# Query, key and value experts on the fp32 rows and weights as loaded, in place of three products of high and low parts

**Trace summary.** One profiled execution on the slowest core, in us unless ns is written; L12 is line 12 of the kernel. 1 busy time (PEld: TensorE's weight loads), 2 busy tenths in 40 slices (PEclk: granted clock), 3 DMA queues, 4 the chain that ended last, 5 costly groups with the idle time before them and its releaser, 6 DMA issues.

```text
span 2066.0 us, 40455 instructions
## 1 busy us (share of the span) xinstructions
PE 1995.0 (97%) x15011; PEld 1588.1 (77%) x15011; DVE 1493.5 (72%) x1568; ACT 1063.7 (51%) x1266; POOL 45.8 (2%) x31
## 2 busy tenths in 40 slices
PE   5999999999999999999999999999999999995888
PEld 4887778777787778777787778777787778772876
DVE  5677777777777777777777777777777777768766
ACT  2455555555555555555555555555555555554551
POOL 8000000000000000000000000000000000000000
PEclk8999999999999999999999999999999999997889
DMA  4554444544445444454454444544445445436120
GB/s 154 124 128 113 119 100 106 132 111 110 103 112 132 103 108 114 112 126 101 101 130 112 118 100 107 132 110 110 105 112 132 102 107 116 112 87 262 70 104 10
DMA packets 111654, 234.74 MB, mean 114 GB/s; under 512 B 20065, under 2 KB 21761, under 8 KB 104321
## 3 DMA queue, kind: packets, MB, share of 16 engines
q1 hardware_dynamic: 111618, 234.29, 45.5%
HBM read 77.95 MB, written 0.54 MB: 38 GB/s over the span
## 4 chain that ended last, share of the span: by engine, by line
PE 95%; DVE 3%; ACT 1%; DMA 1%; issue 0%; SPq 0%; ACTq 0%; DVEq 0%
PE ps L563 26%; PE ps L566 26%; PE ps L593 19%; PE ps L605 17%; PE ps L782 2%; PE ps L838 2%; PE ps L760 1%; DVE early_r L1095 1%; DMA arena<-in_wq 1%; PE ps L870 1%; PE ps L554 0%; DVE arena L1116 0%; DVE early L1159 0%; ACT arena_r L962 0%; PE ps L859 0%
## 5 line engine op out<-in xcount | busy, mean ns | idle before, releaser
L1116 DVE TENSOR_TENSOR arena<-arena 128x1024 f32<-128x1024 f32 x392 | 480.3, 1225 | 388.4 <-ACT arena L899 367.7
L899 ACT ACTIVATE arena<-ps 128x1024 f32<-128x1024 f32 x392 | 380.8, 1024 | 468.6 <-PE ps L593 387.7
L1116 DVE TENSOR_TENSOR arena<-arena,probs_high 128x1024 f32<-128x1024 f32 x392 | 480.0, 1225 | 57.3 <-ACT probs_high L899 32.4
L593 PEld LDWEIGHTS ps<-q_stack,k_stack 97*128 97x128 f32 x3136 | 421.3, 190 | 66.4 <-issue 41.2
L593 PE MATMUL ps<-q_stack,k_stack 97*128 97x256 f32 x3136 | 450.4, 286 | 0.8 <-ACT arena L899 0.8
L899 ACT ACTIVATE probs_high<-ps 128x1024 f32<-128x1024 f32 x392 | 379.8, 1023 | 115.1 <-DVE arena L1116 79.0
L566 PE MATMUL ps<-ctx_high,w_split 128*128 128x512 f32 x1568 | 394.5, 394 | 0.6 <-DVE k_split L1101 0.6
L563 PE MATMUL ps<-w_split,ctx_high 128*128 128x512 f32 x1568 | 392.8, 392 | 0.0
L566 PEld LDWEIGHTS ps<-ctx_high,w_split 128*128 128x128 f32 x1568 | 283.1, 190 | 51.8 <-DVE k_split L1101 0.8
L563 PEld LDWEIGHTS ps<-w_split,ctx_high 128*128 128x128 f32 x1568 | 281.7, 189 | 50.6
L906 ACT ACTIVATE k_split<-ps,small 128x512 fp32r<-128x512 f32 x196 | 134.9, 688 | 262.9 <-PE ps L566 262.9
(11 more groups left out here) (211 smaller groups left out, 770.9 us busy)
## 6 DMA issues: line engine op xcount, KB each, us to landing
k_stack<-k_split SPq DMA_DIRECT2D x1176, 128.0 KB, 2.5
staging<-in_ctx SPq DMA_DIRECT2D x49, 1024.0 KB, 5.6
wup<-in_wup SPq DMA_DIRECT2D x1, 4096.0 KB, 15.1
wgate<-in_wgate SPq DMA_DIRECT2D x1, 4096.0 KB, 13.8
wdown<-in_wdown SPq DMA_DIRECT2D x1, 4096.0 KB, 25.0
wup<-in_wproj SPq DMA_DIRECT2D x2, 2048.0 KB, 10.2
wgate<-in_wproj SPq DMA_DIRECT2D x1, 2048.0 KB, 8.0
oproj<-in_oproj SPq DMA_DIRECT2D x1, 2048.0 KB, 13.4
```

The lines of the kernel that those rows point to most:

```text
L593: mm = pe.matmul(ps[:, 2 * (s % 2) + j // 2, (j % 2) * T:(j % 2 + 1) * T], stk[0:STACK, HG * g + j, kt * P:(kt + 1) * P], q_stk[0:STACK, H ...
L899: act.activation(probs(s), ps[:, 2 * (s % 2):2 * (s % 2) + 2, :], ACT.Exp, scale=SCALE).then_inc(exp_done, 1)
L1116: v.tensor_tensor(acc[:, HG * g:HG * (g + 1), :], acc[:, HG * g:HG * (g + 1), :], probs(s), ALU.add).then_inc(summed, 1)
```

**Starting point.**

| what | value |
|---|---|
| time before, median of 3 runs | 2068.64 us (2067.62 to 2071.47) |
| the profiled execution: its time / its span | 2067.7 us / 2066.0 us |
| TensorE matmul (PE) busy | 1995.0 us, 97% |
| TensorE weight load (PEld) busy | 1588.1 us, 77% |
| VectorE (DVE) busy | 1493.5 us, 72% |
| ScalarE (ACT) busy | 1063.7 us, 51% |
| chain that ended last, by engine | PE 95%, DVE 3%, ACT 1%, DMA 1% |
| matmuls of the changed line L838 | 144, the first at 2005.1 us, the last at 2040.8 us |
| L554 (query projection at the start, plain fp32): products in the code / recorded matmuls | 16 / 32, of 256 columns each |

**Computes.**

```python
def _L0_ffn_ref(hidden_states, sim_matrix, gates, q_proj, k_proj, v_proj, o_proj):
    ...
    rw = _gating(hidden_states, sim_matrix, gates)
    q = jnp.einsum('bte,bted->btd', rw, jnp.einsum('btc,ecd->bted', hidden_states, q_proj))
    k = jnp.einsum('bte,bted->btd', rw, jnp.einsum('btc,ecd->bted', hidden_states, k_proj))
    v = jnp.einsum('bte,bted->btd', rw, jnp.einsum('btc,ecd->bted', hidden_states, v_proj))
    scores = jnp.einsum('bqd,bkd->bqk', q, k) * scale
    ...
    attn = jnp.einsum('bqk,bkd->bqd', jax.nn.softmax(scores, axis=-1), v)
    mixed = attn[:, :, None, :] * rw[..., None]
    return jnp.einsum('bted,edc->btc', mixed, o_proj)
...
x = x + _L0_ffn_ref(_layernorm(x, axis=-1), ...)
```

**Patch.** The query, key and value experts' products take `z3T` (the normed rows, turned) and the weights in fp32 as they were loaded, one product in place of three. The twelve ScalarE and VectorE passes over weight halves that made their parts go, and so do the two that made the parts of `z3T`. TensorE waits for the load of the weights instead. The split of the output experts' weights, and all else, stays.

```diff
@@ -214,11 +214,8 @@
 
 
         wproj = [wgate[:, :, 0:EW], wup[:, :, 0:EW], wup[:, :, EW:2 * EW]]
-        wproj_lo = [wgate_r[:, :, 0:EW], wup_r[:, :, 0:EW], wup_r[:, :, EW:2 * EW]]
-        wproj_hi = [up_hi[0], up_hi[1], wgate_r[:, :, EW:2 * EW]]
         oproj_lo = gate_hi[:, :, :, :].rearrange("p s c n -> p (s c) n")
         oproj_hi = staging_r[:, :, :, :].rearrange("p s c n -> p (s c) n")
-        z3_hi, z3_lo = (sums_r[:, i * CT:(i + 1) * CT, :] for i in range(2))
         mix_lo = sums_r[:, 2 * CT:2 * CT + ET, :]
         x2 = by_token(early[:, 0])
         z3 = by_token(early[:, 2])
@@ -305,10 +302,10 @@
         taps_made, yT_copied, tapped, driven, scanned, left_added, right_added, state_added = (sem(n) for n in (
             "taps_made", "yT_copied", "tapped", "driven", "scanned", "left_added", "right_added", "state_added"))
         out_stored = sem("out_stored")
-        hi_done = {n: sem(f"{n}_hi_done") for n in tail_loaded if n != "wo"}
-        lo_done = {n: sem(f"{n}_lo_done") for n in tail_loaded if n != "wo"}
-        zz_hi_done, zz_lo_done, h_made, h_hi_done, down_used, z3_hi_done, z3_lo_done, mix_hi_done, mix_lo_done = (
-            sem(n) for n in ("zz_hi_done", "zz_lo_done", "h_made", "h_hi_done", "down_used", "z3_hi_done", "z3_lo_done",
+        hi_done = {n: sem(f"{n}_hi_done") for n in tail_loaded if n in ("wgate", "wup", "wdown", "oproj")}
+        lo_done = {n: sem(f"{n}_lo_done") for n in tail_loaded if n in ("wgate", "wup", "wdown", "oproj")}
+        zz_hi_done, zz_lo_done, h_made, h_hi_done, down_used, mix_hi_done, mix_lo_done = (
+            sem(n) for n in ("zz_hi_done", "zz_lo_done", "h_made", "h_hi_done", "down_used",
                              "mix_hi_done", "mix_lo_done"))
 
         block = es.enter_context(nc.Block())
@@ -817,9 +814,7 @@
                 mm.then_inc(escores_made, 1)
 
             for w, name in enumerate(("wq_e", "wk_e", "wv_e")):
-                pe.wait_ge(z3_hi_done, 1)
-                pe.wait_ge(hi_done[name], 2)
-                pe.wait_ge(lo_done[name], 2)
+                pe.wait_ge(tail_loaded[name], 16)
                 for t in range(QT):
                     i = w * QT + t
                     if i >= 3:
@@ -830,14 +825,9 @@
                         if i == 3 * QT - 1 and half == 1:
                             expert_scores()
                         cols = slice(half * 512, (half + 1) * 512)
-                        w_hi, w_lo = wproj_hi[w][:, :, cols], wproj_lo[w][:, :, cols]
-                        for n, (z_part, w_part) in enumerate(((z3_hi, w_hi), (z3_hi, w_lo), (z3_lo, w_hi))):
-                            if i == 0 and half == 0 and n == 2:
-                                pe.wait_ge(z3_lo_done, 1)
-                            for c in range(CT):
-                                mm = pe.matmul(ps[:, PROJ_BANK[i] + half, :], z_part[:, c, t * P:(t + 1) * P],
-                                               w_part[:, c, :], start=(n == 0 and c == 0),
-                                               stop=(n == 2 and c == CT - 1))
+                        for c in range(CT):
+                            mm = pe.matmul(ps[:, PROJ_BANK[i] + half, :], z3T[:, c, t * P:(t + 1) * P],
+                                           wproj[w][:, c, cols], start=(c == 0), stop=(c == CT - 1))
                     mm.then_inc(proj_made, 1)
 
             pe.wait_ge(pr_ready, QT)
@@ -1023,21 +1013,12 @@
                     gate_hi_part(f // CF + 1)
                 if f in (2 * CF - 1, 3 * CF - 1):
                     down_hi_part((f + 1) // CF)
-                if f in (FT - 4, FT - 2):
-                    half = (f - FT + 4) // 2
-                    hi_part("wq_e", chunk(wproj_hi[0], half), chunk(wproj[0], half))
-            for half in range(2):
-                hi_part("wk_e", chunk(wproj_hi[1], half), chunk(wproj[1], half))
             root(rstd[:, :], var_ready, var_rooted, 2)
             root(sumsq[:, :], sumsq_ready, sumsq_rooted, 2)
             act.wait_ge(z3_turned, 1)
             act.activation(z3T, ps[:, 2:4, :], ACT.Copy).then_inc(z3T_copied, 1)
-            act.wait_ge(z3T_copied, 1)
-            act.activation(z3_hi, z3T, ACT.Copy).then_inc(z3_hi_done, 1)
             act.wait_ge(shifted, 1)
             act.activation(route[:, 5], route[:, 4], ACT.Exp).then_inc(gated_exp, 1)
-            for half in range(2):
-                hi_part("wv_e", chunk(wproj_hi[2], half), chunk(wproj[2], half))
             hi_part("oproj", oproj_hi, oproj[:, :, :])
             act.wait_ge(qk_turned, 1)
             act.activation(qkT.rearrange("p w q -> p (w q)"), ps[0:EH, 5, :], ACT.Copy).then_inc(qkT_copied, 1)
@@ -1218,10 +1199,6 @@
 
             def down_lo(ch):
                 lo_part("wdown", down_chunk(wdown_r, ch), down_chunk(wdown, ch), down_hi[:, ch % 2], ch + 1)
-
-            def expert_lo(w, half):
-                lo_part(("wq_e", "wk_e", "wv_e")[w], chunk(wproj_lo[w], half), chunk(wproj[w], half),
-                        chunk(wproj_hi[w], half), half + 1)
 
             def oproj_lo_part(half):
                 part = slice(half * ET // 2, (half + 1) * ET // 2)
@@ -1311,14 +1288,10 @@
                     gate_lo(f // CF + 1)
                 if f in (2, 2 * CF, 3 * CF):
                     down_lo(f // CF + 1 if f == 2 else f // CF)
-                if f in (FT - 3, FT - 1):
-                    expert_lo(0, (f - FT + 3) // 2)
             for t in range(QT):
                 v.wait_ge(down_done, t + 1)
                 chained(v.tensor_tensor(x2[:, t, :], ps[:, 6 + t, :], x1[:, t, :], ALU.add))
             norm_tokens(x2, z3, 2, z3_ready)
-            expert_lo(1, 0)
-
             for t in range(QT):
                 chained(v.tensor_tensor_reduce(result[:, t, :], z3[:, t, :], z3[:, t, :], 1.0, 0.0, ALU.mult, ALU.add,
                                                fewcol[:, 0, t:t + 1]))
@@ -1331,9 +1304,6 @@
 
                 return ap.rearrange("p (t o) -> p t o", o=1).to_broadcast([P, QT, EXPERTS])
 
-            v.wait_ge(z3_hi_done, 1)
-            v.tensor_tensor(z3_lo, z3T, z3_hi.bitcast(F32), ALU.subtract).then_inc(z3_lo_done, 1)
-            expert_lo(1, 1)
             logits, gated, active, weights = (route[:, i] for i in range(4))
             chosen = route[:, 6]
             v.wait_ge(logits_made, 1)
@@ -1387,9 +1357,7 @@
                     v.wait_ge(proj_used, i + 1)
                     v.tensor_reduce(qkv[:, w, t, :], weighted[:, i % 2, :].rearrange("p (e d) -> p d e", e=EXPERTS), AX_X,
                                     ALU.add).then_inc(qkv_ready, 1)
-                    if i < 2:
-                        expert_lo(2, i)
-                    elif i < 4:
+                    if i in (2, 3):
                         oproj_lo_part(i - 2)
             v.wait_ge(pr_ready, QT)
             chained(v.reciprocal(fewcol[:, 7, :], fewcol[:, 5, :]))
```

**Forecast.** The prediction took the expert stage to be bound by TensorE's pace: 8.8 us lost there less 2.7 us given back ahead makes +6.1 us, so 2068.64 becomes 2074.8 us, between 2072.3 and 2077.6 us.

**Outcome.** Change in run time: +0.33%.

The changed kernel takes 2075.93 us, the median of 7 runs (2075.06 to 2076.87); the kernel before takes 2067.69 us over 7 runs (2067.51 to 2072.21). The ratio is 1.0033, with a 95% interval of 1.0022 to 1.0045: slower by 0.3%. The medians lie 8.2 us apart and the averages of the same runs 6.9 us; the ratio goes with the averages, since the runs of the kernel before spread over 4.7 us. The profiled execution took 2075.46 us with a span of 2073.7 us, 7.7 us more than before.

A forecast was written before the change was run, and what follows sets the result against it.

The forecast's parts named there:

- Pace of the fp32 product: Expert products: 96 fp32 records at an estimated 0.43 us take 41.3 us against 32.5 us before, so TensorE loses 8.8 us.
- The counterstory: Expert products: 0.20 us a record, loss 5.9 us, earlier clock return gives 1.5 us; about 2070.3 us; within 0.2% given 0.13.
- Time given back ahead of the stage: Ahead of the expert products: dropped query and key weight splits free about 0.6 us and 2.1 us, together 2.7 us.
- The clock: Start of the expert products: granted clock of 0.53 over the first 3.2 us should cost about the same in both kernels.
- The sum: Whole kernel: +8.8 - 2.7 = +6.1 us, so 2074.8 us; slower by over 0.2% given 0.84.
- hides behind: Expert stage: VectorE's work on each result is covered by TensorE, which works without a pause from first to last product.

**Why the prediction was right, with one step that missed.**

**The main cause.** A product of fp32 operands is recorded as two matmuls, and each takes 0.429 us for 512 columns at full clock (70 in 30.00 us), 0.858 us in all. The three products of high and low parts that it replaces take 0.227 us each, 0.68 us. TensorE works without a pause in this stage and the end of the kernel hangs on it, so 48 products cost 41.1 us in place of 32.6: 8.5 us more. This was shown in three ways: by the two traces, by a run in which TensorE never slowed down (41.52 us against the 33.1 us that the stage before has without its low clock), and by a run with only the value experts changed, which lengthened the stage by 2.85 us, a third of 8.5.

**Pace of the fp32 product: right.** The prediction had taken it from the query projection at the kernel's start, plain fp32 with 256 columns, at 0.21 us a record and so 0.43 us for 512. It said 8.8 us more; 8.5 were measured. The counterstory, 0.20 us a record (5.00 us over all 25, the cut ones too), gives 38.4 us for the stage; the stage with the clock held at 1.00 took 41.5. It also had an earlier return of the clock give back 1.5 us, where the clock took 1.3 us more. The Trainium skill, "FP8 and Floating Point Precision", section "TensorE Precision Notes", has a true fp32 product as four passes through the array. By the Trainium skill, "TensorE: Matmul & The Clock Gate", section "Wait — 56ns, not 53.3ns?", back-to-back matmuls of 512 columns start 215.7 ns apart at full clock. Four of them are 0.863 us, an estimate from the two pages. The trace agrees: two records of 0.429 us are 0.858 us. The three products of parts took 0.227 us each, 5% above that figure, so 0.68 us: the one product saves no TensorE time.

**Time given back ahead of the stage: right, 2.49 us for 2.7.** Of twelve passes over weight halves and two over the rows only two had stood on the chain: VectorE's 2.20 us ahead of the residual addition and its 2.29 us ahead of the sum of squares. With fp32 products but all the splits still made, the first expert product came 17.69 us behind the last gate product, as before; without them 15.20 us. The first gave 0.5 us and the second 2.1, less 0.1 for a copy that is no longer overlapped. ScalarE's 10.9 and VectorE's 13.9 us of saved busy time are otherwise off the chain.

**The clock: the step that missed.** The prediction took the low clock over the start of the stage to cost the same in both. It cost 1.4 us before and 2.7 after. While TensorE waits for the third norm, from about 1992 to 1996.6 us, the granted clock falls from 1.00 to 0.50 (1.2 GHz). It stayed there for 13.65 us in both kernels and was back at 1.00 20.5 us behind the last gate product before and 20.6 us after, although the stage started 2.5 us earlier. The earlier start was spent at half clock: 5.4 us of it instead of 2.8. With the splits still made, the start was late again and the stage 1.02 us shorter; with TensorE kept busy through the wait, the clock never fell and the stage was 2.72 us shorter. So of the 2.49 us given back, 1.3 were lost again. These sizes are each from one profiled execution. By the Trainium skill, "TensorE: Matmul & The Clock Gate", section "What's actually happening", the low clock is the resting state and activity lifts it; the run with TensorE kept busy agrees, as unused matmuls alone held it at 1.00.

**The sum.** 8.5 + 1.3 - 2.5 - 0.1 behind the stage is 7.2 us; the traces differ by 7.7, of which 0.5 lies ahead of the MLP's gate products, in work that the change doesn't touch. The prediction said 6.1 us more and 2074.8 us; 2075.93 us were measured, inside its range of 2072.3 to 2077.6, and slower, to which it gave 0.84. The 1.1 us that it is off are of the size of the clock step; kernels with the same cross attention reached this stage up to 1.5 us apart, so how near the time came to the forecast is in part luck.

**What was not asked.** That VectorE "hides behind" TensorE was true but close: in the kernel before with TensorE kept busy, TensorE waited 1.25 us on VectorE for the first four results, which took back nearly all of the 1.4 us that the clock gave its stage. How the clock behaves behind the last expert product stays open: the stretch there took from 21.5 to 23.7 us in the six profiled executions, with a mean granted clock from 0.63 to 0.82 in its first part.

**What to carry to other kernels.**

Where TensorE sets the pace, take a product's time from rows of the same kind in the same trace: here one fp32 product cost 0.858 us and three of fp32r parts 0.68 us, so dropping the parts pays only if the splits stand on the chain for more than the difference. Of 25 us of splits that went, the chain held 2.5. And a start brought forward into a stretch at half clock gives back less than it looks, here 1.2 of 2.5 us: before counting it, read where the clock falls and where it comes back.

**What the runs showed of the hardware.**

- The granted clock came back 20.5, 20.6, 21.0 and 20.7 us behind the last gate product in four kernels (before, changed, changed with the splits still made, only the value experts changed), whose first expert product came 17.69, 15.20, 17.69 and 17.69 us behind it. Counted from where it had fallen, it came back after 13.65, 13.65, 13.66 and 13.65 us. TensorE did some work in that low stretch ahead of the expert products (transposes of 1.98 us, logits of 3.6 us). Why the stretch has this length was not tried.
- Two fp32 logits stretches of the same 16 records, of 16 columns each: 3.60 us at 1.2 GHz and 1.96 us at 2.4 GHz, 0.12 us a record for 16 columns beside 0.21 for 256 and 0.429 for 512. The small fp32 products cost more than their columns account for.
- 26 unused matmuls ahead of the stage made the changed kernel 3.9 us faster (2075.93 to 2072.03 us).
